# New engine orders in a ternary feed-forward kernel, with y's remainder formed by TensorE

## What was changed

VectorE, ScalarE and TensorE get new orders. The remainder of y, formerly a subtraction on VectorE, is now made by TensorE, which adds minus the identity times `y_hi` onto y in PSUM, and a ScalarE copy. Chunk 1 is scaled in bf16 and widened by ScalarE; of chunk 11 VectorE scales three tiles directly and ScalarE widens one. TensorE's warming matmuls in the early part go from 2 + 5 + 2 + 3 to 2 + 1 + 2 + 1. Lines of the diff that only add or drop blank lines are not shown.

```diff
 NQ = 4
 QUAD = 2048
-DIRECT = {0: 1, 1: 1, 4: 2, 6: 2, 8: 2, 9: 1, 10: 1, 11: 1, 12: 2}
+DIRECT = {0: 1, 4: 2, 6: 2, 8: 2, 9: 1, 10: 1, 11: 3, 12: 2}
 FC_CHUNKS = 9
...
         row_f = sb("row_f", [P, 1], F32)
         row_block_f = sb("row_block_f", [P, 1], F32)
         block_mean = sb("block_mean", [P, P], BF16)
-        diag = sb("diag", [P, P], F32)
+        neg_eye = sb("neg_eye", [P, P], F32R)
         gram_diag = sb("gram_diag", [P, MT, P], F32)
         ms = sb("ms", [P, MT], F32)
         ms_eps = sb("ms_eps", [P, MT], F32)
...
         cond_step = sem("cond_step")
         y_mm = sem("y_mm")
         y_hi_ready = sem("y_hi_ready")
+        y_rest = sem("y_rest")
         y_lo_ready = sem("y_lo_ready")
         abs_ready = sem("abs_ready")
...
                 nc.scalar.copy(y_hi[:, 2 * bank:2 * bank + 2, :].rearrange("p t r -> p (t r)"),
                                y_ps[:, cols]).then_inc(y_hi_ready, 1)
+            def y_low(bank):
+                act.wait_ge(y_rest, bank + 1)
+                cols = slice(bank * 512, (bank + 1) * 512)
+                nc.scalar.copy(y_lo[:, 2 * bank:2 * bank + 2, :].rearrange("p t r -> p (t r)"),
+                               y_ps[:, cols]).then_inc(y_lo_ready, 1)
             def fourth(q):
                 act.wait_ge(h_lo_ready, q + 1)
...
                     nc.scalar.copy(cond_w[rows, m, b * C:(b + 1) * C],
                                    cond_sel[rows, m, :]).then_inc(cond_ready, 1)
             digit(0)
             y_high(0)
+            digit(1)
             y_high(1)
-            digit(1)
+            y_low(0)
+            y_low(1)
             digit(2)
+            widen(1)
+            widen(2)
             digit(3)
-            widen(2)
             digit(4)
             widen(3)
             relu(0)
             digit(5)
+            high(0)
             square(0)
+            widen(5)
             digit(6)
-            high(0)
-            widen(5)
+            relu(1)
             digit(7)
-            relu(1)
+            square(1)
+            high(1)
+            widen(7)
             digit(8)
-            widen(7)
-            square(1)
+            relu(2)
             digit(9)
-            high(1)
-            widen(9)
-            relu(2)
-            digit(10)
             square(2)
             high(2)
+            widen(9)
+            relu(3)
+            digit(10)
+            square(3)
+            fourth(0)
             widen(10)
+            fourth(1)
             digit(11)
-            fourth(0)
-            fourth(1)
             widen(11)
-            relu(3)
-            square(3)
             digit(12)
             high(3)
             widen(12)
...
             dve.wait_ge(dve_consts, 7)
             nc.vector.tensor_scalar(block_mean[:, :], col_block[:, :], row_block_f[:, 0:1], 0.5 / GROUP,
                                     ALU.is_equal, ALU.mult).then_inc(dve_consts, 1)
-            nc.vector.tensor_scalar(diag[:, :], col_i[:, :], row_f[:, 0:1], None, ALU.is_equal
+            nc.vector.tensor_scalar(neg_eye[:, :], col_i[:, :], row_f[:, 0:1], -1.0, ALU.is_equal, ALU.mult
                                     ).then_inc(dve_consts, 1)
             dve.wait_ge(small_in, 16)
...
                 nc.vector.tensor_reduce(cond_sel[:, m, :], cond_mul[:, m, :, :], AX.X, ALU.add
                                         ).then_inc(picked, 1)
-            def y_low(bank):
-                dve.wait_ge(y_hi_ready, bank + 1)
-                cols = slice(bank * 512, (bank + 1) * 512)
-                tiles = slice(2 * bank, 2 * bank + 2)
-                nc.vector.tensor_tensor(y_lo[:, tiles, :].rearrange("p t r -> p (t r)"), y_ps[:, cols],
-                                        y_hi[:, tiles, :].rearrange("p t r -> p (t r)").bitcast(F32),
-                                        ALU.subtract).then_inc(y_lo_ready, 1)
             absolute(0)
             dve.wait_ge(bias_step, B + 1)
             nc.vector.tensor_tensor(bias_lo[:, :, :], bias_rhs[:, :, :], bias_hi[:, :, :].bitcast(F32),
                                     ALU.subtract).then_inc(bias_lo_ready, 1)
             half(0)
+            absolute(1)
             shift(0)
-            absolute(1)
             difference(0)
             half(1)
             shift(1)
+            difference(1)
+            absolute(2)
             scale_direct(0)
-            difference(1)
-            absolute(2)
-            y_low(0)
             half(2)
-            y_low(1)
+            shift(2)
             absolute(3)
-            scale_direct(1)
+            difference(2)
+            scale(1)
             half(3)
-            shift(2)
             absolute(4)
-            difference(2)
             shift(3)
+            scale(2)
+            difference(3)
             half(4)
-            difference(3)
             absolute(5)
-            scale(2)
             shift(4)
+            difference(4)
+            scale(3)
+            absolute(6)
             half(5)
-            absolute(6)
-            difference(4)
-            scale(3)
             shift(5)
             absolute(7)
+            difference(5)
             half(6)
-            difference(5)
+            scale_direct(4)
+            scale(5)
+            shift(6)
             absolute(8)
-            shift(6)
             half(7)
-            scale_direct(4)
             difference(6)
-            absolute(9)
-            scale(5)
             shift(7)
             half(8)
+            absolute(9)
             difference(7)
             shift(8)
             scale_direct(6)
+            difference(8)
+            scale(7)
             absolute(10)
-            difference(8)
             half(9)
-            scale(7)
             shift(9)
+            difference(9)
             absolute(11)
-            difference(9)
             half(10)
             scale_direct(8)
+            absolute(12)
+            half(11)
+            scale(9)
             shift(10)
-            scale(9)
             low(0)
             difference(10)
-            low(1)
-            absolute(12)
-            half(11)
+            shift(11)
+            half(12)
+            shift(12)
             scale_direct(9)
             scale(10)
-            shift(11)
+            low(1)
             difference(11)
-            half(12)
-            scale(11)
+            difference(12)
             scale_direct(10)
             low(2)
-            shift(12)
-            difference(12)
+            scale(11)
+            scale_direct(11)
             fold(0)
-            scale_direct(11)
             scale(12)
             fold(1)
             low(3)
...
             dve.wait_ge(gram_mm, 1)
             nc.vector.tensor_tensor(gram_diag[:, :, :], gram_ps[:, :, :],
-                                    diag[:, :].unsqueeze(1).to_broadcast([P, MT, P]), ALU.mult).then_inc(ms_step, 1)
+                                    neg_eye[:, :].bitcast(F32).unsqueeze(1).to_broadcast([P, MT, P]),
+                                    ALU.mult).then_inc(ms_step, 1)
             dve.wait_ge(ms_step, 1)
             nc.vector.tensor_reduce(ms[:, :], gram_diag[:, :, :], AX.X, ALU.add).then_inc(ms_step, 1)
             dve.wait_ge(ms_step, 2)
-            nc.vector.tensor_scalar(ms_eps[:, :], ms[:, :], 0.25 / (NQ * 4 * P), EPS / 64, ALU.mult,
+            nc.vector.tensor_scalar(ms_eps[:, :], ms[:, :], -0.25 / (NQ * 4 * P), EPS / 64, ALU.mult,
                                     ALU.add).then_inc(ms_step, 1)
             dve.wait_ge(rinv_ready, 1)
             for m in range(MT):
...
                                           skip_group_check=True)
                 mm.then_inc(y_mm, 1)
+            def y_remainder(bank):
+                pe.wait_ge(dve_consts, 9)
+                pe.wait_ge(y_hi_ready, bank + 1)
+                nc.tensor.matmul(y_ps[:, bank * 512:(bank + 1) * 512], neg_eye[:, :],
+                                 y_hi[:, 2 * bank:2 * bank + 2, :].rearrange("p t r -> p (t r)"),
+                                 start=False, stop=True, skip_group_check=True).then_inc(y_rest, 1)
             pe.wait_ge(dve_consts, 1)
             idle(14)
             y_product(0)
...
             y_bias(1)
             idle(2)
             means(2)
-            idle(5)
+            idle(1)
+            y_remainder(0)
+            y_remainder(1)
+            idle(2)
             means(3)
             first_product(0, 0)
             means(4)
             first_product(1, 0)
-            idle(2)
+            idle(1)
+            first_product(2, 0)
             means(5)
-            idle(3)
+            first_product(2, 1)
             means(6)
-            first_product(2, 0)
-            first_product(2, 1)
-            means(7)
             first_product(3, 0)
             first_product(3, 1)
+            means(7)
             first_product(4, 0)
             means(8)
             first_product(4, 1)
+            first_product(5, 0)
             means(9)
```

(51 more changed lines are left out.)

## What the kernel has to compute

```python
w = L0_cond_weights[itok]                                  # one 64x64 matrix a batch entry
y = einsum('bct,bcd->bdt', x, w) + fside[itok][:, :, None]
def ternary(W):                                            # groups of 64 weights, bf16
    s = clip(mean(abs(Wg)), 1e-8); return clip(round(Wg / s), -1, 1) * s
h  = square(relu(y @ ternary(W_fc).T))                     # 512 -> 2048
hn = h * rsqrt(mean(h * h) + eps)
out = x + hn @ ternary(W_proj).T                           # 2048 -> 512
```

## The kernel as it stood

| | before |
|---|---|
| time, median of 3 | 65.49 us (65.35 to 65.55) |
| profiled execution, span of its slowest core (core 4) | 62.9 us |
| spans of the 8 cores | 61.9 to 62.9 us |
| granted TensorE clock | 0.993 to 1.000 |
| busy: TensorE / VectorE / ScalarE | 53.2 / 50.8 / 43.6 us |
| `w_tern` digit (ScalarE), 1024 / 2048 elements | 1054 / 1904 ns |
| `wt` widening copy (ScalarE), 1024 / 1536 elements | 1041 / 1469 ns |
| `y_hi` copy from PSUM (ScalarE), 512 elements | 589 ns |
| `y_lo` subtraction (VectorE), 512 elements | 683 ns |
| `wt` direct scaling (VectorE), 512 / 1024 elements | 686 / 1218 ns |
| `w_tern` scaling in bf16 (VectorE), 1024 / 1536 elements | 684 / 956 ns |
| bias matmul over 512 columns, fp32r (TensorE) | 388 to 442 ns |

### Its profile

How to read it: one execution, slowest core, us unless ns; L and a number is a source line. 1 busy time by engine, 2 the same in 40 slices (tenths; PEclk the granted TensorE clock), 3 DMA queues, 4 the chain that set the end, 5 groups by cost and what they waited for, 6 DMA issues and landing times.

```text
span 62.9 us, 938 instructions; the slowest of 8 cores (61.9 to 62.9 us)
## 1 busy us (share of the span) xinstructions
PE 53.2 (85%) x323; PEld 41.1 (65%) x326; DVE 50.8 (81%) x100; ACT 43.6 (69%) x49; POOL 9.6 (15%) x23
## 2 busy tenths in 40 slices
PE   2996799779989999689999929999999994999800
PEld 0331685338639999479798728975888883898400
DVE  4489688999999994999999999997499409995530
ACT  5638307600897999996999999999999998600000
POOL 3999970000000000000000000000005000003100
PEclk9999999999999999999999999999999999999997
DMA  0899999999999999999800000000000960000053
GB/s 0 227 200 126 182 126 145 173 159 155 176 184 158 177 167 161 187 161 174 148 18 0 0 0 10 0 0 0 5 0 0 206 128 0 0 0 0 0 195 138
DMA packets 2740, 6.12 MB, mean 97 GB/s; under 512 B 304, under 2 KB 560, under 8 KB 2736
## 3 DMA queue, kind: packets, MB, share of 16 engines
q0 software_dynamic: 2016, 4.72, 48.1%
q1 hardware_dynamic: 720, 1.35, 7.2%
HBM read 9.21 MB, written 0.52 MB: 155 GB/s over the span
## 4 chain that ended last, share of the span: by engine, by line
DMA 36%; ACT 15%; issue 15%; DVE 10%; PE 10%; POOL 8%; POOLq 0%; DVEq 0%; ACTq 0%
DMA w_raw<-w_all 29%; POOL w_raw L270 8%; DMA h<-h 7%; PE acc_ps L694 6%; DVE w_tern L437 4%; ACT h L313 3%; ACT h L324 3%; ACT w_tern L292 3%; ACT wt L299 2%; PE acc_ps L680 2%; ACT z_relu L306 2%; ACT h_hi L328 2%; PE gram_ps L653 1%; DVE wt L444 1%; DVE w_diff L429 1%
## 5 line engine op out<-in xcount | busy, mean ns | idle before, releaser
L292 ACT ACTIVATE w_tern<-w_diff 128x1024 int16<-128x1024 bf16 (+2 forms) x13 | 16.3, 1251 | 7.1 <-DVE w_diff L429 7.0
L643 PE MATMUL z_ps<-y_hi,wt 128*128 128x256 f32 x64 | 16.6, 297 | 0.0
L643 PE MATMUL z_ps<-y_lo,wt 128*128 128x256 f32 x64 | 15.7, 282 | 0.0
L643 PEld LDWEIGHTS z_ps<-y_hi,wt 128*128 128x128 f32 x64 | 12.2, 190 | 0.4
L643 PEld LDWEIGHTS z_ps<-y_lo,wt 128*128 128x128 f32 x64 | 12.2, 191 | 0.1
L680 PE MATMUL acc_ps<-wt,h_hi 128*128 128x512 f32 x24 | 10.0, 416 | 2.0 <-ACT wt L299 1.2
L627 PE MATMUL mean_ps<-w_abs,block_mean 128*128 128x256 bf16 (+2 forms) x50 | 8.7, 296 | 2.5 <-DVE w_abs L407 1.4
L429 DVE TENSOR_TENSOR w_diff<-w_raw,w_off 128x1024 int16<-128x1024 int16 (+2 forms) x13 | 10.5, 807 | 0.1
L299 ACT CAST wt<-w_tern 128x1024 fp32r<-128x1024 bf16 (+1 forms) x8 | 9.6, 1202 | 0.9 <-DVE w_tern L437 0.7
L680 PE MATMUL acc_ps<-wt,h_lo 128*128 128x512 f32 x24 | 9.4, 392 | 0.0
L702 PE MATMUL acc_ps<-warm 128*128 128x512 bf16 x25 | 7.8, 446 | 1.3 <-DVE warm L464 1.2
(11 more groups left out here) (57 smaller groups left out, 61.9 us busy)
## 6 DMA issues: line engine op xcount, KB each, us to landing
w_raw<-w_all POOLq DMA_DIRECT2D x4, 512.0 KB, 21.3
w_raw<-w_all POOLq DMA_DIRECT2D x7, 256.0 KB, 11.1
x_sb<-x SPq DMA_DIRECT2D x2, 256.0 KB, 4.9
h<-h POOLq DMA_DIRECT2D x1, 512.0 KB, 4.5
out<-x_sb SPq DMA_DIRECT2D x2, 256.0 KB, 2.2
small_sb<-small SPq DMA_DIRECT2D x1, 291.0 KB, 2.8
w_raw<-w_all POOLq DMA_DIRECT2D x2, 128.0 KB, 5.9
```

Source lines behind the costliest of these rows:

```text
L292: nc.scalar.activation(part(w_tern, c).bitcast(I16), part(w_diff, c).bitcast(BF16), ACT.Tanh, scale=DIGIT_SCALE).then_inc(digit_ready, 1)
L643: mm = nc.tensor.matmul(z_ps[:, q % 2, j * ROWS:(j + 1) * ROWS], fc_stationary(q, j, t), y[:, t, :], start=(t == 0 and y is y_hi), stop=(t ...
```

## Measured

The edit saved 5.2% of the run time.

| | before | after |
|---|---|---|
| time, median of 4 | 65.52 us (65.35 to 66.02) | 61.94 us (61.41 to 62.12) |
| ratio, with its 95% interval | | 0.948 (0.944 to 0.953) |
| profiled execution: time / span of its slowest core | span 62.9 us | 62.12 / 60.3 us |
| last projection starts, mean of 8 cores of the profiled execution | 55.26 us | 52.50 us |

A forecast was written before the change was run, and what follows sets the result against it. ScalarE was taken to set the end, TensorE as second limit. The last projection starting near 52.2 against 55.67 us gave 3.4 us at best, less 0.7 us for hand-overs: 2.7 us less, 62.8 us, range 61.9 to 64.6 us.

The forecast's parts named there:

- The lead at the start: ScalarE's digit 2 starts near 13.9 us; chunks 2 and 3 end about 1.4 us earlier, digit 9 about 0.6 us.
- The wait for chunk 9: Chunk 9 still lands at 24.85 us, so VectorE gains there only the 1.1 us of work now ahead of that wait.
- Chunk 11: Chunk 11's new split between VectorE and ScalarE takes another 0.9 us off ScalarE.
- The fold: On VectorE, the fold, which held it 2.58 us and with it TensorE, comes behind the direct scaling of chunk 11.
- TensorE's tail: First projection still near 37.4 us, about 3.4 us of work already done; last projection near 52.2 us against 55.67 us.
- tight hand-overs between the queues: Hand-overs between three in-order queues give back some 0.7 us of the 3.4 us gain, leaving 2.7 us.
- The way to a slower end: Late widenings stall means, halves and later chunks, or the clock falls early; 2 us of stalls give 66.2 us; slower 0.09.

## Review

### Why the prediction came out as it did

**Main cause.** The kernel went from 65.52 to 61.94 us mainly because the new engine orders, with fewer warming matmuls in them, and the split of chunk 11 leave TensorE almost no time without useful work. In the mean of the 8 cores it goes from its first product of W_fc to the last projection in 38.36 us instead of 40.89: it is idle for 0.52 us instead of 2.25, one warming matmul (0.25 us) is left there of five (1.42 us), and its other work takes 0.4 us more. The first product starts 0.23 us earlier; together the last projection starts 2.76 us earlier.

With the new orders alone, fewer warming matmuls included, the kernel took 63.18 us beside 64.85 for the one before (0.976, interval 0.970 to 0.982), about half of the gain. TensorE's idle time ahead of its first projection fell from 1.39 to 0.37 us there, but behind it a wait of 1.25 us for the widening of chunk 11 was left, which only the split takes away. How much of this half comes from the orders and how much from the dropped warming matmuls was not tried.

From the digit of chunk 9 to the last projection the traces show 22.83 us before, 20.63 us with the new orders alone, 20.04 us with the whole change. Of those first 2.2 us, the fold's place gives about 0.8: moving it behind the direct scaling in the kernel before, and nothing else, gave 0.991 of the time and made that stretch 22.0 us. How the other 1.4 us split between the earlier `relu(3)`, the earlier squares and the earlier second product of chunk 8 was not tried one by one; with TensorE's old tail put back alone the kernel took 69.42 us, so its order and ScalarE's belong together. The other half, from 63.18 us down to 61.94, is the split of chunk 11 (0.83 us of the tail) and likely y's remainder (0.64 us at the start); the widening of chunk 1 was not tried by itself.

**What bounds the kernel.** The prediction held that ScalarE is almost never idle and sets the end, with TensorE the second limit. ScalarE is indeed almost never idle: from 18 to 37 us it worked 18.33 of 19 us before and 18.80 after, in the mean of 8 cores. But after the change TensorE is at least as tight a limit: it worked 17.84 us of that stretch before and 18.84 after, and ahead of the last projection it waits only 0.28 us on the slowest core.

**The lead at the start.** The prediction had VectorE, freed of the two subtractions, let ScalarE's digit of chunk 2 start near 13.9 us, keep 1.4 us of lead on chunks 2 and 3, and have 0.6 us of it left at chunk 9 with `high(1)` and `relu(2)` done. The digit of chunk 2 started at 14.35 us in the mean of 8 cores (16.18 before), though at 15.31 us on the slowest, where VectorE waited 1.43 us for chunk 3 to land. The digits and widenings of chunks 2 and 3 ended at 20.31 us instead of 21.71: the 1.4 us came as forecast. The 0.6 us at chunk 9 did not: its digit started at 32.46 us against 32.43. The lead went into `high(1)` and `relu(2)`, about 1.9 us of ScalarE, which were done by then. The forecast had counted from core 4, whose digit of chunk 9 came at 32.86 us; it and core 5 (32.70) had waits behind chunk 3 that the six other cores lacked. With the subtraction put back alone the first product started 0.64 us later and the kernel took 62.14 us; the intervals (0.952 to 0.971, and 0.944 to 0.953) touch and the times differ by 0.2 us, so the earlier start is shown, and its worth in time is likely, not shown.

**The wait for chunk 9.** VectorE's gain was to be capped by this chunk landing at 24.85 us. On the slowest core it did not bind: VectorE came to the chunk at 25.77 us, after it had landed, with more work behind it. On two others VectorE did wait for it, 0.57 and 0.44 us, until 25.29 and 25.35 us; so the landing is no fixed time.

**Chunk 11.** The prediction took 0.9 us off ScalarE. With this split undone alone, digit 11 to last projection took 8.64 us instead of 7.81, 0.83 us more, and ScalarE's widening took 1.47 us instead of 0.62 (62.43 us in all). It is paid for on VectorE: the direct scaling of 1536 elements takes 1.75 us, that in 16 bits 0.96 us. The Trainium skill, "VectorE: DVE Perf Modes", section "What auto-detection actually checks", has an operation on two tensors pack elements by two only where every tensor is 16-bit. By that rule, the trace agrees: the form that writes fp32r takes 1.8 times as long. It paid here since VectorE would otherwise have waited longer for the accumulating DMA: 1.5 us with the split undone, 0.96 us with it.

**The fold.** It was to come behind the direct scaling of chunk 11 and hold up TensorE no more. So it was: VectorE's wait for the DMA fell from 2.58 to 0.96 us, and TensorE's of 0.86 us ahead of the last tile of chunk 11 is gone. It is still in the chain: the DMA's 4.55 us, fold, scaling of chunk 12, second fold and the last remainder run straight into the last projection.

**TensorE's tail.** The prediction kept the first projection at 37.4 us with 3.4 us of its work already done, and took 0.7 us off the gain for tight hand-overs between the queues: 2.7 us. In the mean of the cores the first projection started at 38.18 us (36.99 before), 1.2 us later and without waiting, since TensorE was full: the 3.4 us moved ahead of it found only some 2.5 us of room, 1.15 us of former idle time, 1.17 us of dropped warming matmuls and 0.23 us of earlier start. From there to the last projection it took 14.32 us instead of 18.27, 3.95 us less: the 3.4 us as forecast, and 0.6 us less idle time. Together 2.8 us. So the 2.7 us came out partly by luck: the loss of 0.7 us was of about the right size, but it was a full TensorE and not hand-overs that took it.

That the medians differ by 3.6 us and not 2.8 comes mostly from the kernel before: its profiled execution, at 62.9 us of span, was about 0.8 us faster than the median that it stood for. The 61.94 us lie only 0.04 us inside the range (61.9 to 64.6 us).

**The way to a slower end** was stalls of the means and an early fall of the clock. It did not come about in the whole change (granted clock 0.992 to 1.000), but it was the right thing to fear, and 2 us was too small a price. With the edits alone in the old orders TensorE waited 1.58 and 4.8 us, the granted clock of the slowest core fell to a mean of 0.66 and 0.55 in the stretches of 5 us behind them, so most of each ran at 1.2 and not 2.4 GHz, and the kernel took 73.44 us. The Trainium skill, "TensorE: Matmul & The Clock Gate", section "What's actually happening", has a gate that passes half or all of the clock's pulses by how busy the array has lately been; the traces agree: with the fold put back ahead of the direct scaling of chunk 11, matmuls of core 1 start 0.23 us apart before a wait of 3.1 us and 0.43 us apart behind it.

### What to carry to other kernels

Move work between engines and re-order the queues as one change, and test them apart: here the same three edits cost 8.6 us in the old orders and, with the new ones, were part of a gain. Put long independent work (here 1.75 us of scaling) ahead of an operation that waits for a DMA; behind it the kernel took 4 to 5 us more. Count what a full engine has to do before trusting an earlier start: here 3.4 us of work moved into a stretch with 2.5 us of room, and the first projection came 1.2 us later. Price a wait of TensorE of some microseconds at more than itself, from a run that shows the clock behind it, and let work that is ready early fill the queue ahead of work that depends on the longest chain.

### What was not expected of the hardware

- A swap of two VectorE instructions, the fold and the direct scaling of chunk 11, cost 4 to 5 us, and the wait of TensorE that it made was 3.1 us. On the two cores that went on at full clock behind that wait the span was 61.9 and 62.6 us, on the six others 63.2 to 65.2 us; the granted clock did not fall on every core.
- Behind a wait of about 1.6 us two of eight cores fell to 1.2 GHz for a time and six did not, in the kernel with the edits in the old orders and in that with TensorE's old tail. With the subtraction put back a wait of 2.2 us near 14 us was followed by matmuls of 0.41 us instead of 0.28 us on one core, and waits of 1.4 us on the other seven were not.
- The clock also fell without such a wait: in the kernel before with the fold behind the direct scaling, core 6 had a granted clock of 0.78 from 11 to 13 us and 0.75 from 13 to 18 us, though from its first warming matmul at 1.2 us on TensorE had waited at most 0.51 us at a time. So how long a wait brings the clock down is not settled by these runs.
- The time of a run is the span of its slowest core and 1.7 to 1.9 us in every run here, from 61.4 to 73.8 us.
